# Fp32 attention scores: one product of 128 tokens, or two of 64 on the array's quadrants

## The diff under test

Each score product of 128 tokens becomes two of 64, which write partitions 0 to 63 and 64 to 127 of the same columns of the same bank. The waits that stood right ahead of the scores stand ahead of the last quarter of the projection, which is moved behind them; a slot with no projection (the first three) has one product in its place whose output the scores overwrite.

```diff
                 for t in range(TT):
                     for e in range(2):
                         rows = slice(DH * e, DH * (e + 1))
-                        mm = pe.matmul(ps[:, SCORE + e, t * JN:(t + 1) * JN], q_sb[rows, t * P:(t + 1) * P],
-                                       k_sb[rows, u, :], start=True, stop=True)
+                        for c in range(2):
+                            mm = pe.matmul(ps[DH * c:DH * (c + 1), SCORE + e, t * JN:(t + 1) * JN],
+                                           q_sb[rows, t * P + DH * c:t * P + DH * (c + 1)], k_sb[rows, u, :],
+                                           start=True, stop=True)
                 mm.then_inc(s_s_mm, 1)
...
                 if yv:
                     out_ready(b, u)
-                    project(b, u, range(TT))
+                    project(b, u, range(TT - 1))
...
                 when(pe, s_q, g + 1)
                 if ff:
                     when(pe, s_res, TT * (ff[0] - 1) + ff[1] + 1)
+                if yv:
+                    project(b, u, [TT - 1])
+                else:
+                    pe.matmul(ps[:, SCORE, 0:N], xt_hi[:, 1, 0, 0:P], xt_hi[:, 1, 0, :], start=True, stop=True)
                 scores(u)
```

## The computation

```python
x = layernorm(x)                                # (8, 512, 512)
q = layer_norm(x, g_norm) @ Wq                  # 16 heads of 64
k, v = split(context @ Wkv)                     # 77 context tokens
k, v = [null_k; k], [null_v; v]                 # 78 rows
sim  = einsum('bhid,bhjd->bhij', q * s, k * s)  # 512 x 78 a head: the product that is changed
attn = softmax(where(mask, sim, -max))
out  = layer_norm((attn @ v) @ Wout, g_out)
x    = x0 + tanh(g_xattn) * out
x    = x + tanh(g_ffn) * (layernorm(x) @ W[idx] + b[idx])   # W[idx]: one of eight experts
```

## Baseline

| | |
|---|---|
| median of 3 runs | 736.42 us |
| the profiled execution's own time | 735.95 us |
| its span in the profile | 734.2 us |
| TensorE busy, matmuls / weight loads | 98% / 75% of the span |
| VectorE / ScalarE / GpSimd busy | 66% / 40% / 34% |
| mean granted TensorE clock | 0.998 of full speed |
| TensorE's share of the chain that ended last | 91% |

### Its profile

How to read it: one execution, slowest core, us unless ns; L and a number is a source line. 1 busy time by engine, 2 the same in 40 slices (tenths; PEclk the granted TensorE clock), 3 DMA queues, 4 the chain that set the end, 5 groups by cost and what they waited for, 6 DMA issues and landing times.

```text
span 734.2 us, 11800 instructions
## 1 busy us (share of the span) xinstructions
PE 721.2 (98%) x4214; PEld 548.8 (75%) x4214; DVE 483.7 (66%) x923; ACT 293.2 (40%) x491; POOL 249.0 (34%) x247
## 2 busy tenths in 40 slices
PE   8999999999999999999999999999999999999886
PEld 7977777777777777777777777777777777777565
DVE  4945757686567766676657766676757774476664
ACT  7533443543353423543344333542425332443421
POOL 2113324343333333243432433343333332243223
PEclk9999999999999999999999999999999999999999
DMA  7964311100121003100131003100120003000101
GB/s 225 329 205 124 110 52 67 53 23 9 67 96 38 9 1 123 51 23 9 51 109 37 9 0 123 51 23 9 51 80 9 0 9 116 17 1 29 58 21 66
DMA packets 29253, 45.59 MB, mean 62 GB/s; under 512 B 10641, under 2 KB 10657, under 8 KB 29225
## 3 DMA queue, kind: packets, MB, share of 16 engines
q1 hardware_dynamic: 28933, 44.87, 18.3%
q0 software_dynamic: 288, 0.35, 0.3%
q10 hardware_dynamic: 4, 0.00, 0.0%
HBM read 31.77 MB, written 13.43 MB: 62 GB/s over the span
## 4 chain that ended last, share of the span: by engine, by line
PE 91%; DVE 4%; DMA 3%; issue 1%; ACT 1%; SPq 0%; POOL 0%; DVEq 0%; ACTq 0%
PE ps L503 21%; PE ps L505 20%; PE ps L504 20%; PE ps L566 9%; PE ps L607 9%; PE ps L573 8%; PE ps L579 2%; PE ps L509 2%; DMA stage<-in_L_xattn_Wkv 2%; DMA xin<-in_x 1%; DMA stage<-in_L_xattn_Wq 1%; DVE row L1013 1%; DVE row L1006 0%; DVE y_stat L1135 0%; DVE x_stat L909 0%
## 5 line engine op out<-in xcount | busy, mean ns | idle before, releaser
L1051 DVE TENSOR_TENSOR prob<-ps,mask_bias 128x312 f32<-128x312 f32 x128 | 55.8, 478 | 145.1 <-PE ps L566 145.1
L1228 POOL TENSOR_TENSOR prob<-prob,s_top 128x624 f32<-128x624 f32 x63 | 77.6, 1231 | 208.4 <-DVE s_top L1104 207.9
L837 ACT ACTIVATE o_hi<-ps 128x512 fp32r<-128x512 f32 x64 | 38.2, 598 | 219.7 <-PE ps L607 219.7
L503 PE MATMUL ps<-xt_hi,wq_hi 128*128 (+1 forms) x256 | 105.6, 413 | 0.2 <-DVE xt_lo L925 0.2
L503 PE MATMUL ps<-wo_hi,o_hi 128*128 128x512 f32 x256 | 104.3, 407 | 0.9 <-DVE o_lo L1066 0.9
L505 PE MATMUL ps<-wo_lo,o_hi 128*128 128x512 f32 x256 | 101.1, 395 | 0.0
L504 PE MATMUL ps<-wo_hi,o_lo 128*128 128x512 f32 x256 | 101.0, 394 | 0.0
L505 PE MATMUL ps<-xt_lo,wq_hi 128*128 (+1 forms) x256 | 100.3, 392 | 0.0
L504 PE MATMUL ps<-xt_hi,wq_lo 128*128 (+1 forms) x256 | 100.0, 390 | 0.0
L1239 POOL TENSOR_TENSOR prob<-prob,s_rcp 128x624 f32<-128x624 f32 x63 | 81.7, 1297 | 34.7 <-DVE s_rcp L1061 34.7
L566 PEld LDWEIGHTS ps<-k_sb,q_sb 64*128 64x128 f32 x1024 | 62.1, 187 | 23.3 <-issue 23.3
(11 more groups left out here) (113 smaller groups left out, 1204.6 us busy)
## 6 DMA issues: line engine op xcount, KB each, us to landing
xin<-in_x SPq DMA_DIRECT2D x32, 256.0 KB, 3.0
x_res<-in_x SPq DMA_DIRECT2D x8, 1024.0 KB, 5.1
out<-row SPq DMA_DIRECT2D x30, 256.0 KB, 2.4
stage<-in_L_xattn_Wkv SPq DMA_DIRECT2D x6, 512.0 KB, 6.2
k_dram<-k_st SPq DMA_DIRECT2D x8, 308.0 KB, 5.5
k_sb<-k_dram SPq DMA_DIRECT2D x16, 154.0 KB, 2.7
v_sb<-v_dram SPq DMA_DIRECT2D x16, 154.0 KB
stage<-in_L_xattn_Wq SPq DMA_DIRECT2D x4, 512.0 KB, 6.6
```

Source lines behind the costliest of these rows:

```text
L503: pe.matmul(out_ap, a_hi, b_hi, start=(first and n == 0), stop=False)
L1051: dve.tensor_tensor(prob[:, u % 2, TT * e:TT * (e + 1), :], psum_scores(e), mask_bias[:, bass.ds(b, 1), :].to_broadcast([P, TT, JN]), ALU. ...
L1228: pool.tensor_tensor(prob[:, i, :, :], prob[:, i, :, :], spread(s_top[:]), ALU.subtract)\
```

## Timing with the edit

The kernel now needs 2.9% less time.

The changed kernel takes 714.19 us (median of 4 runs, 713.51 to 715.57), against 736.13 us for the kernel before in the same comparison. The ratio is 0.9707, 95% interval 0.9684 to 0.9730: 21.9 us less, or 2.9%. The profiled execution took 715.57 us, with a span of 713.8 us.

What follows compares the result with a forecast made beforehand. TensorE, busy for 98% of the span, was taken to bound the kernel. Eight score groups a slot, each 0.03 us shorter, save 0.25 us, or 16 us in 64 slots, with little from the waits: 720 us, range 706 to 742 us.

Steps and rivals of the forecast that it cites:

- TensorE's order bounds the slots, so what the scores lose is paid 64 times: TensorE, busy for 98% of the span, runs scores between projection and weighted values; their 1.05 us step counts 64 times.
- Both heads run side by side on the row halves: Score products before the change: sixteen records run in pairs, one head on each row half, 0.11 us a pair.
- Rows and columns compose into groups of four: Split score products: if row and column halves combine, 32 records run as eight groups of four instead of eight pairs.
- What a group of four costs: Split score products: 0.07 to 0.09 us a group, from the pair's 0.11 us with loading halved; 0.08 us saves 16 us.
- The strongest way to slower: Split scores: only two records at once, sixteen pairs at 0.09 us, scores grow 0.55 us, about 772 us; slower overall 0.25.
- The moved waits give little: Ahead of the scores: the 0.32 us gap, against a projection step of about 0.23, at most goes to a new place.

## Review

### Why the prediction came out right, with one term mis-sized

**TensorE's order bounds the slots, so what the scores lose is paid 64 times: right.** The step from the scores to the next group went from 1.05 to 0.70 us; 0.35 us x 64 = 22.4 us, and 21.9 us was measured (736.13 to 714.19 us). No other engine took any of it back: TensorE stays busy for 98% of the shorter span, and VectorE still stands idle 121.9 us for the scores, where it was 145.1 us.

**Both heads run side by side on the row halves: right.** The two heads' products take different row halves: partitions 0 to 63 and 64 to 127. With all of the first head's products ahead of the second's, the kernel before took 770.08 us instead of 737.16, and its first records followed singly, 0.11 us apart; as a pair, one of each head, they had cost 0.111 us.

**Rows and columns compose into groups of four: right, and the main cause of the gain.** The change made the scores shorter because records with half the weight columns run four at a time, on the two row halves and the two column halves of the output at once: eight groups of 0.067 us a slot in place of eight pairs of 0.111 us. With the same split products in another order, all of the first head ahead of all of the second, the kernel took 736.63 us, 22 us more than the changed one and as much as the kernel before (one run): there, pairs started 0.07 us apart, and the step to the next group was 1.02 us. The Trainium skill, TensorEngine Tiling (Array Packing), Key Properties, states that tiles can load weights and multiply in parallel; the trace agrees, with four loads that end within 0.02 us of each other.

**What a group of four costs: the term that was mis-sized.** The prediction took it at 0.08 us, with the loading part of the pair's 0.11 us halved, which saves 0.25 us in a slot and 16 us in all, for 720 us. It measured 0.067 us; put into the same sum, that gives (0.111 - 0.067) x 8 x 64 = 22.5 us, or 714 us. The step behind the estimate read the pair's 0.11 us as one part loading and one part streaming, with only the first to be halved. But the two overlap, and the longer one sets the pace. In the kernel before it was the load: with only 39 of the 78 key columns streamed (half of the scores left out), a pair still cost 0.111 us and the kernel took 735.71 us. In the changed kernel the load of 64 columns lies under the streaming of 78: with 39 columns streamed a group fell to 0.057 us and the kernel took 707.83 us. So the seven steps between groups save 7 x (0.111 - 0.067) = 0.31 us a slot, and the first group, which ends 0.30 instead of 0.34 us after its start, the remaining 0.04 us.

**The strongest way to slower, only two records at once, sixteen pairs at 0.09 us: not so in this order.** Nor did the order that brings pairs back cost the 36 us forecast for them: with all of the first head's split products ahead of the second's, the kernel came out level with the kernel before (736.63 us). A pair cost 0.07 us and not 0.09 us, and the trace shows more than twice as many records under way in the middle of a slot's scores (14) as near either end (6), which is read as the two heads overlapping there.

**The moved waits give little: right.** With the waits and the projection's last quarter moved and the products not divided, the time stood at a ratio of 1.000 to the kernel before (0.998 to 1.002). The gap ahead of the scores, 0.32 us between starts where the projection's own step is 0.23 us, is the same before, after and in that kernel. The Trainium skill, TensorEngine Tiling (Array Packing), Key Properties, states that a change of tiling mode drains TensorE; the trace shows a longer gap at that change, but no run here took the change away, so that the drain is its cause is not shown.

### What to carry to other kernels

When fp32 products with few columns to stream stand on the critical path, see first whether loading weights or streaming sets the pace: cut the streamed columns in a trial and look at the step between records. If it doesn't move, try products with half the weight columns, two for one, whose pieces stand on different parts of the array: here they took the step of the scores from 1.05 to 0.70 us. The order of issue matters as much as the split. In the changed kernel every four products in a row cover the two row halves and the two column halves; with all of one row half first, the gain was gone. The order with all of one column half first was not tried.

### What the runs showed of the hardware beyond that

Fp32 records with 128 weight columns follow one another every 0.11 us whether one row half is in use or both, and with 78 streamed columns as with 39. Two heads that the program keeps apart still overlap in part. In both kernels with all of one head ahead of the other, more records are under way in the middle of the scores than near either end: 14 against 6 with split products, and 6 against 2 with products of 128 tokens. That gives back part of what the order costs: sixteen singles at 0.11 us would need 1.76 us, and in the kernel with products of 128 tokens the step was 1.55 us.
